# Self-attention maxima added on VectorE, part of the cross-attention mask added on VectorE, and a new order of all engines

## What was changed

The two selecting matmuls of each of the four m steps are gone. The step now transposes the negated maxima alone into PSUM, and VectorE adds them onto the query rows that are still in SBUF from the S step; ScalarE's copy of m is gone. For head groups 0 and 2 of the cross-attention the four mask matmuls are gone; VectorE adds a float mask to the scores from PSUM into a new SBUF tile (two instructions of 480 columns), takes the maxima from that tile, and ScalarE's exponentials read it. The orders of all five lists and the banks are new, and a turn of the loop begins at another place. Of the lists, those of TensorE and VectorE are shown.

```diff
 SCHEDULE = {
     "tensor": """
-        f:av0+1@3 n:xT+3@4 f:m3+1@0 f:av1+1 n:cT+3@1 f:st7+1@6 x:y0+2@0 f:st4+1@6 f:st6+1@2 f:st5+1@4 x:y1+2
-        f:av2+1@4 f:av3+1 x:k0+3@1 f:ot+1@6 x:q0+3@2 g:aoT+1@4 x:k1+3@6 g:logits+1@3 x:k3+3@5 x:dots0+3@6
-        f:hT+2@2 x:q1+3@4 x:v0+3@3 f:qk+2@0 x:dots1+3@4 x:q2+3@6 x:k2+3@3 f:S0+2@1 f:S2+2@2 x:q3+3@0 g:pos+1@1
-        f:S1+2@6 x:dots2+3@2 x:PT0+3@4 x:PT1+3@5 f:sc1+2@6 f:sc2+2@0 x:v1+3@4 x:dots3+3@0 f:sc0+2@2 x:AV0+3@7
-        x:PT2+3@4 x:AV1+3 x:PT3+3@5 f:sc3+2@2 f:S3+2@4 f:m0+2@6 x:AV2+3@5 x:AV3+3 f:sc4+2@2 x:PT4+3@4 f:m1+2@1
-        g:combT+1@0 f:sc5+2@6 f:v+2@4 x:PT5+3@3 f:st0+2@0 x:AV4+3@2 f:st2+2@6 f:m2+2@3 x:AV5+3 f:st3+2@0
-        x:PT7+3@4 f:sc7+2@6 x:PT6+3@5 g:b2+1@3 f:st1+2@0 x:AV6+3@5 x:AV7+3 f:sc6+2@6
+        x:v0+2@6 x:q2+2@0 x:q1+2@2 f:qk+1@5 x:q3+2@2 x:dots2+2@0 g:pos+0@4 f:S0+1@6 f:S2+1@5 x:dots1+2@2
+        f:S3+1@6 x:PT0+2@7 x:k3+2@1 f:S1+1@6 x:PT1+2@5 x:v1+2@7 f:sc1+1@0 f:sc0+1@4 x:dots3+2@2 x:AV0+2@6
+        x:PT2+2@1 f:sc2+1@4 x:PT3+2@0 x:AV1+2 f:m0+1@1 x:AV2+2@7 f:v+1@5 f:sc3+1@0 x:AV3+2 x:PT4+2@4 f:st1+1@2
+        f:m1+1@1 x:PT5+2@0 f:sc4+1@6 x:AV4+2@4 f:st0+1@2 f:st2+1@0 x:AV5+2 g:combT+0@7 x:PT7+2@6 f:sc5+1@2
+        x:PT6+2@5 f:st3+1@0 f:av0+1@7 f:sc6+1@2 f:sc7+1@0 f:av1+1 f:m2+1@6 x:AV6+2@5 x:AV7+2 g:b2+0@0 f:m3+1@4
+        n:xT+3@1 n:cT+3@3 f:st5+1@6 x:y0+2@2 f:st4+1@0 f:st7+1@4 f:st6+1@6 x:y1+2 f:av2+1@0 f:av3+1 x:k1+3@3
+        f:ot+1@6 x:q0+3@0 x:k0+3@4 x:k2+3@1 g:aoT+1@6 x:dots0+3@4 g:logits+1@2 f:hT+2@3
         """,
...
     "vector": """
-        n:xhat+3 f:negmax6+1 x:out_lo2+2 x:out_lo3+2 n:xT_lo+3 n:cT_lo+3 n:stats+4 x:x1+2 x:kT0+3 f:ao+1
-        f:stats+2 x:kT1+3 g:logits+1 f:hs+2 x:kT3+3 x:negmax0+3 f:hT_lo+2 g:router+1 f:qk_lo+2 x:inv0+3
-        x:negmax1+3 f:S2+2 x:inv1+3 x:kT2+3 g:slots+1 x:inv2+3 x:negmax2+3 x:PT1+3 f:negmax2+2 x:inv3+3 x:inv5+3
-        f:negmax1+2 x:negmax3+3 f:negmax0+2 x:inv4+3 x:PT3+3 f:negmax3+2 f:S3+2 x:out_lo0+3 f:negmax4+2 x:inv7+3
-        g:combT+1 f:negmax5+2 x:PT5+3 x:inv6+3 f:v+2 x:out_lo1+3 x:PT7+3 f:negmax7+2 g:resid_b2+1
+        x:negmax0+2 g:logits+0 f:hT_lo+1 g:router+0 f:qk_lo+1 x:inv0+2 x:inv1+2 x:negmax2+2 x:negmax1+2
+        g:slots+0 x:kT3+2 x:PT1+2 x:inv3+2 x:inv2+2 f:negmax1+1 f:negmax0+1 x:negmax3+2 x:inv4+2 f:negmax2+1
+        x:PT3+2 f:m0+1 x:inv5+2 x:inv6+2 x:out_lo0+2 f:negmax3+1 x:inv7+2 x:out_lo1+2 f:m1+1 x:PT5+2 f:negmax4+1
+        f:v+1 g:combT+0 f:negmax5+1 x:PT7+2 f:negmax6+1 f:negmax7+1 x:out_lo2+2 f:m2+1 x:out_lo3+2 f:m3+1
+        g:resid_b2+0 n:xT_lo+3 n:cT_lo+3 n:stats+4 n:xhat+4 x:x1+2 x:kT1+3 f:ao+1 f:stats+2 x:kT0+3 x:kT2+3
+        f:hs+2
         """,
...
+MASKED_ON_VECTOR = (0, 2)
...
+            maskf = sb(att, "maskf", [P, SC, T])
...
+                    nc.vector.tensor_scalar(maskf[:], mf[:], -MASKED, MASKED, ALU.mult, ALU.add).then_inc(prep_v, 1)
...
+            masked = t("masked_dots", [P, 2, 2, SC, 2, T])
...
-                readers |= {f"x:dots{g}": [(scalar_x, f"exp{2 * g}"), (scalar_x, f"exp{2 * g + 1}")] for g in range(4)}
+                readers |= {f"x:dots{g}": [(vector_x, f"masked{g}")] if g in MASKED_ON_VECTOR else
+                            [(scalar_x, f"exp{2 * g}"), (scalar_x, f"exp{2 * g + 1}")] for g in range(4)}
...
-                readers |= {f"f:m{g}": [(scalar_f, f"m{g}")] for g in range(HEAD_GROUPS)}
+                readers |= {f"f:m{g}": [(vector_f, f"m{g}")] for g in range(HEAD_GROUPS)}
...
                     for odd in range(2):
-                        for s in range(SC):
+                        for s in range(SC if g not in MASKED_ON_VECTOR else 0):
...
                             last = nc.tensor.matmul(to[:, at:at + T], qT[r:r + DH, i, s * P:(s + 1) * P], kT[r:r + DH, i, :],
-                                                    start=False, stop=True, skip_group_check=True)
+                                                    start=g in MASKED_ON_VECTOR, stop=True, skip_group_check=True)
                     last.then_inc(tensor_x.sem, tensor_x.one(f"dots{g}"))
...
                 def f_m(b, g):
                     to = tile(b, f"f:m{g}", (vector_f, f"negmax{2 * g}"), (vector_f, f"negmax{2 * g + 1}"))
-                    for part in range(2):
-                        nc.tensor.matmul(to[:, 0:S], sel[32 * g:32 * g + 32, part, :], qkc[32 * g:32 * g + 32, part, 0, :],
-                                         start=part == 0, stop=False, skip_group_check=True)
                     for c in range(SC):
                         last = nc.tensor.matmul(to[:, c * P:(c + 1) * P], fneg[:, c, g, :], identr[:],
-                                                start=False, stop=True, skip_group_check=True)
+                                                start=True, stop=True, skip_group_check=True)
                     last.then_inc(tensor_f.sem, tensor_f.one(f"m{g}"))
                 def f_st(b, p):
                     g = p // 2
-                    to = tile(b, f"f:st{p}", (scalar_f, f"m{g}"))
+                    to = tile(b, f"f:st{p}", (vector_f, f"m{g}"))
                     for c in range(SC):
...
-                        last = nc.scalar.activation(probs[:, g % 2, j % 2, k], tile_of(f"x:dots{g}")[:, at:at + T],
+                        dots = (masked[:, MASKED_ON_VECTOR.index(g) % 2, j % 2, k // 2, k % 2] if g in MASKED_ON_VECTOR
+                                else tile_of(f"x:dots{g}")[:, at:at + T])
+                        last = nc.scalar.activation(probs[:, g % 2, j % 2, k], dots,
                                                     ACT.Exp, bias=negmax[:, j, k:k + 1], accum_out=sums[:, j, k:k + 1])
...
-                def f_m(b, g):
-
-                    wait(act, b, (tensor_f, f"m{g}"), (tensor_f, f"sc{2 * g}"), (tensor_f, f"sc{2 * g + 1}"))
-                    nc.scalar.activation(QK[:, g, 0, :], tile_of(f"f:m{g}")[:, 0:S], ACT.Identity,
-                                         bias=one_col).then_inc(scalar_f.sem, scalar_f.one(f"m{g}"))
...
+                def x_masked(b, g):
+
+                    at, before = MASKED_ON_VECTOR.index(g), {g: prev for g, prev in ((0, (0, 1)), (2, (2, 1)))}[g]
+                    used = [(scalar_x, f"exp{2 * before[0] + k}", before[1]) for k in range(2)]
+                    wait(dve, b, (tensor_x, f"dots{g}"), *used)
+                    to = masked[:, at % 2]
+                    for odd in range(2):
+                        last = nc.vector.tensor_tensor(
+                            to[:, odd], tile_of(f"x:dots{g}")[:, odd * 512:odd * 512 + 4 * T].rearrange("p (s i t) -> p s i t", s=SC, i=2),
+                            maskf[:].unsqueeze(2).to_broadcast([P, SC, 2, T]), ALU.add)
+                    last.then_inc(vector_x.sem, vector_x.one(f"masked{g}"))
+                    wait(dve, b, (vector_x, f"masked{g}"), (scalar_x, f"exp{2 * g}", 1), (scalar_x, f"exp{2 * g + 1}", 1))
+                    nc.vector.tensor_reduce(negmax[:, 2 * g:2 * g + 2], to.rearrange("p o s i t -> p o (s i) t"),
+                                            AX, ALU.max, negate=True).then_inc(vector_x.sem, vector_x.one(f"negmax{g}"))
+
                 def x_negmax(b, g):
+                    if g in MASKED_ON_VECTOR:
+                        return x_masked(b, g)
                     wait(dve, b, (tensor_x, f"dots{g}"), (scalar_x, f"exp{2 * g}", 1), (scalar_x, f"exp{2 * g + 1}", 1))
...
+                def f_m(b, g):
+
+                    wait(dve, b, (tensor_f, f"m{g}"), (tensor_f, f"sc{2 * g}"), (tensor_f, f"sc{2 * g + 1}"))
+                    nc.vector.tensor_tensor(QK[:, g, 0, :], tile_of(f"f:m{g}")[:, 0:S], QK[:, g, 0, :].bitcast(F32),
+                                            ALU.add).then_inc(vector_f.sem, vector_f.one(f"m{g}"))
```

More of the change, by code:

```diff
@@ L69 @@
+        f:m1+1@1 x:PT5+2@0 f:sc4+1@6 x:AV4+2@4 f:st0+1@2 f:st2+1@0 x:AV5+2 g:combT+0@7 x:PT7+2@6 f:sc5+1@2
+        x:PT6+2@5 f:st3+1@0 f:av0+1@7 f:sc6+1@2 f:sc7+1@0 f:av1+1 f:m2+1@6 x:AV6+2@5 x:AV7+2 g:b2+0@0 f:m3+1@4
+        n:xT+3@1 n:cT+3@3 f:st5+1@6 x:y0+2@2 f:st4+1@0 f:st7+1@4 f:st6+1@6 x:y1+2 f:av2+1@0 f:av3+1 x:k1+3@3
+        f:ot+1@6 x:q0+3@0 x:k0+3@4 x:k2+3@1 g:aoT+1@6 x:dots0+3@4 g:logits+1@2 f:hT+2@3
         """,
     "scalar": """
-        x:out_hi2+2 x:out_hi3+2 f:m3+1 f:oT0+1 f:exp7+1 n:cT_hi+3 n:xT_hi+3 f:exp5+1 f:exp4+1 f:exp6+1 f:oT1+1
@@ L72 @@
-        g:aoT+1 x:q0+3 f:hT_hi+2 g:router_exp+1 x:exp1+3 x:q1+3 x:exp0+3 f:qk_hi+2 x:v0+3 x:q2+3 f:S0+2 x:exp2+3
-        x:exp3+3 f:S1+2 x:q3+3 x:PT0+3 x:exp5+3 x:exp4+3 x:v1+3 x:PT2+3 x:out_hi0+3 x:exp7+3 x:exp6+3 f:m0+2
-        x:PT4+3 f:m1+2 x:out_hi1+3 f:exp0+2 f:exp2+2 f:m2+2 f:exp3+2 x:PT6+3 f:exp1+2
+        f:hT_hi+1 x:v0+2 g:router_exp+0 x:exp0+2 x:q2+2 x:q1+2 f:qk_hi+1 x:exp1+2 x:q3+2 f:S0+1 f:S2+1 f:S3+1
+        x:PT0+2 x:exp3+2 x:exp2+2 f:S1+1 x:exp4+2 x:exp5+2 x:v1+2 x:PT2+2 x:exp6+2 x:out_hi0+2 x:exp7+2
@@ L75 @@
+        x:out_hi1+2 x:PT4+2 f:exp1+1 f:exp0+1 f:exp2+1 f:exp3+1 x:PT6+2 x:out_hi2+2 f:oT0+1 x:out_hi3+2
```

(21 more changed lines are left out.)

## The computation

```
xn   = layernorm(x) * gamma + beta
q    = xn @ Wq;  k, v = split(context @ Wkv)            # 16 heads of 64
dots = where(mask, q k^T * 64**-0.5, -inf)              # mask 256 x 120
x    = x + softmax(dots) @ v @ Wo + bo
hs   = layernorm(x)
Q, K, V = hs @ q_w + q_b, hs @ k_w + k_b, hs @ v_w + v_b   # 16 heads of 8
ao   = softmax(Q K^T / sqrt(8)) @ V
mla  = concat(ao, 0) @ o_w + o_b
combine = normalised top 2 of softmax(mla @ router_w + router_b)
x    = x + hs + 0.3 * sum_e combine_e * (gelu(mla @ w1_e + b1_e) @ w2_e + b2_e)
```

## Baseline

| what | before |
|---|---|
| median of three runs | 1295.73 us (1295.57 to 1320.74) |
| profiled execution, its own time | 1296.62 us |
| span of its profile | 1294.8 us |
| TensorE matmuls busy | 1151.4 us (89%) |
| VectorE busy | 824.1 us (64%) |
| ScalarE busy | 705.2 us (54%) |
| GpSimd busy | 368.6 us (28%) |
| TensorE's share of the chain that ended last | 67% |

### Profiler output for the unedited kernel

The page is one execution under the profiler, slowest core; times in us unless marked ns, Lnnn a source line. Parts: engine busy times, 40 slices in busy tenths (PEclk is TensorE's granted clock), DMA queues, the critical chain, the costliest instruction groups (busy, mean ns, idle before and its releaser), DMA issues.

```text
span 1294.8 us, 30014 instructions
## 1 busy us (share of the span) xinstructions
PE 1151.4 (89%) x9660; PEld 916.8 (71%) x9660; DVE 824.1 (64%) x1887; ACT 705.2 (54%) x1954; POOL 368.6 (28%) x421
## 2 busy tenths in 40 slices
PE   3868999999999999999999999999873599999950
PEld 3557787877868778687787877878651488888850
DVE  2235766868567685776867768677552377667636
ACT  2225766657566575665757657576421365656530
POOL 0022214233142331423324233241311043444430
PEclk9979999999999999999999999999955799999985
DMA  8210001010010101101011010100001755555539
GB/s 258 95 48 20 18 4 38 2 35 14 22 35 0 35 6 29 35 0 35 4 31 35 0 35 2 33 25 2 26 17 46 269 155 160 168 152 150 151 115 359
DMA packets 61706, 86.31 MB, mean 67 GB/s; under 512 B 10201, under 2 KB 38753, under 8 KB 61473
## 3 DMA queue, kind: packets, MB, share of 16 engines
q1 hardware_dynamic: 49312, 62.06, 16.0%
q0 software_dynamic: 6848, 17.38, 3.8%
q10 hardware_dynamic: 5504, 6.33, 1.4%
HBM read 56.00 MB, written 29.74 MB: 66 GB/s over the span
## 4 chain that ended last, share of the span: by engine, by line
PE 67%; DMA 9%; DVE 5%; issue 5%; SPq 3%; ACT 2%; POOL 1%; ACTq 1%; DVEq 0%; POOLq 0%
PE bank L164 19%; DMA b_of_block<-b_scratch 7%; PE bank L708 5%; PE bank L728 5%; PE bank L820 5%; PE bank L716 4%; PE bank L682 3%; PE bank L781 3%; PE bank L804 3%; PE moe_bank L164 3%; PE bank L702 2%; PE bank L758 2%; PE bank L793 2%; DMA out<-total 2%; DVE fnegmax L1120 1%
## 5 line engine op out<-in xcount | busy, mean ns | idle before, releaser
L558 POOL TENSOR_TENSOR probs<-probs,invs 128x480 f32<-128x480 f32 x128 | 124.4, 988 | 380.2 <-DVE invs L1062 380.2
L921 ACT ACTIVATE probs<-bank,negmax 128x120 f32<-128x120 f32 x512 | 177.3, 375 | 7.4 <-DVE negmax L1056 6.0
L963 ACT ACTIVATE fprobs<-bank 128x1024 f32<-128x1024 f32 x128 | 127.5, 1025 | 70.8 <-PE bank L804 70.7
L1120 DVE TENSOR_REDUCE fnegmax<-bank 128x4 fp32r<-128x1024 f32 x128 | 155.9, 1219 | 7.6 <-PE bank L781 7.2
L164 PEld LDWEIGHTS moe_bank<-w_parts,gelu_parts 128*128 128x128 f32 x1104 | 137.7, 190 | 18.0 <-DVE gelu_parts L1559 10.3
L164 PE MATMUL moe_bank<-w_parts,gelu_parts 128*128 128x256 f32 x1104 | 146.6, 286 | 3.0 <-DVE gelu_parts L1559 0.6
L921 ACT ACTIVATION_READ_ACCUMULATOR probs<-bank,negmax 128x1 f32 x512 | 113.1, 221 | 0.0
L164 PE MATMUL bank<-xT,wq 128*128 128x256 f32 x768 | 108.4, 291 | 0.0
L1411 POOL DMA_INDIRECT experts_scratch<-expert_out,result_rows x92 | 92.5, 1006 | 31.2 <-issue 30.8
L164 PE MATMUL bank<-wo,outT 128*128 128x256 f32 x768 | 98.7, 284 | 0.7 <-DVE outT L1027 0.7
L164 PEld LDWEIGHTS bank<-xT,wq 128*128 128x128 f32 x768 | 96.0, 191 | 4.0
(11 more groups left out here) (233 smaller groups left out, 2313.2 us busy)
## 6 DMA issues: line engine op xcount, KB each, us to landing
w_raw<-in_L_ffn_w SPq DMA_DIRECT2D x23, 512.0 KB, 4.6
slots_in<-experts_scratch SPq DMA_DIRECT2D x16, 512.0 KB, 6.0
rows_in<-rows_scratch SPq DMA_DIRECT2D x23, 260.0 KB, 2.9
w_raw<-w_scratch SPq DMA_DIRECT2D x23, 256.0 KB, 4.1
w_raw_all<-in_L_ffn_w SPq DMA_DIRECT2D x4, 1024.0 KB, 15.9
x_in_tile<-in_x SPq DMA_DIRECT2D x16, 256.0 KB, 3.1
x_plus_bo<-in_x SPq DMA_DIRECT2D x16, 256.0 KB, 3.8
resid_scratch<-resid SPq DMA_DIRECT2D x16, 256.0 KB, 3.3
```

The source lines that it names most:

```text
L558: nc.gpsimd.tensor_tensor(at, at, invs[:, j].unsqueeze(2).to_broadcast([P, 4, T]), ALU.mult).then_inc(pool_x.sem, pool_x.one(f"probs{j}"))
L921: last = nc.scalar.activation(probs[:, g % 2, j % 2, k], tile_of(f"x:dots{g}")[:, at:at + T], ACT.Exp, bias=negmax[:, j, k:k + 1], accum_o ...
L963: nc.scalar.activation(fprobs[:, q:q + 2].rearrange("p h c s -> p (h c s)"), tile_of(f"f:st{p}")[:], ACT.Exp).then_inc(scalar_f.sem, scala ...
L1120: nc.vector.tensor_reduce(fneg[:, :, g, at:at + 33:32].rearrange("p c i -> p i c"), tile_of(f"f:sc{p}").rearrange("p (i c s) -> p i c s", ...
```

## Measured

Change in run time: -0.64%.

The changed kernel takes 1288.35 us (median; 1287.24 to 1289.91), the kernel before beside it 1297.2 us; the ratio is 0.9936, with a 95% interval of 0.9917 to 0.9955. It is faster by 0.64%, about 8 us, clear of the noise but within 2%, where 28 us were forecast.

The account below looks back on a forecast made before the run. TensorE was taken to bound the attention loop; a batch falling from 54.34 to about 52.3 us saves 25 to 34 us over 15 to 16 batches, likeliest 28, giving 1268 us, range 1253 to 1290.

Parts of the forecast that it names:

- What bounds the loop: Attention loop: TensorE is the bound, busy 54.83 of 55 us; a batch goes from 54.34 to about 52.3 us.
- new waits: Attention loop: waits that the new order of the lists brings, perhaps 0.3 to 0.5 us more a batch.
- The count from start to start: TensorE in the loop: removed mask and selecting matmuls save 2.0 to 2.5 us a batch, of 2.76 us counted.
- that it fits: VectorE in the loop: with the added work it would be busy some 43 of 52 us.
- The eight additions: VectorE in the loop: four additions of 256 columns and four of 480 add about 4.2 us a batch.
- Filling and draining: Ends of the attention loop: they stay about as long, since a batch still passes through some three turns.
- The sum over the batches: Attention loop over 15 to 16 batches: 25 to 34 us less, likeliest 28 us less.
- taking the sum off the base time: Whole kernel: 28 us less gives 1268 us, with no term for the first stage.
- the expert stage: Stage of the experts: untouched by the change.

## Review

### Why the prediction was right about the loop and wrong about the time

The main cause of the measured outcome: the change saved some 30 us in the attention loop, and the changed kernel spent 24 us more in the first stage, because TensorE prepared the experts' weights at the pace of 1.2 GHz to the end, while in the kernel before the clock rose at 36.19 us. That is read from one trace of each; the other executions are sorted by their times. The kernel before is not bound to the higher clock, for half of its executions take the time of the lower one.

- **What bounds the loop: right.** The prediction said that TensorE bounds it and that removed matmuls come straight off a turn. A turn went from 54.34 to 52.33 us, where about 52.3 us and some waits were forecast; TensorE stayed busy 54.97 of 55 us. The forecast of 0.3 to 0.5 us of new waits did not come true. Put back without use, in the changed kernel's own orders (both with the wide weight matmuls first), the removed matmuls brought a turn from 52.28 to 54.08 us, so they are 1.80 of the 2.01 us. The count from start to start, 2.0 to 2.5 us, was a little high. The trace of before could have narrowed it: in two of its four m steps the selecting matmuls run in among other matmuls of 32 rows, and cost next to nothing. TensorE's timeline of one of them (start us, us busy, engine, line, operation):

```profile
531.51 0.50 PE L804 MATMUL bank<-QK 32*128 32x256 f32 x4
531.94 0.65 PE L728 MATMUL bank<-PT,V 120*64 120x256 f32 x4
532.53 0.38 PE L804 MATMUL bank<-QK 32*128 32x256 f32 x2
532.54 0.38 PE L790 MATMUL bank<-qkc,sel 32*128 32x256 f32 x1
532.75 0.28 PE L804 MATMUL bank<-QK 32*128 32x256 f32 x2
532.76 0.28 PE L790 MATMUL bank<-qkc,sel 32*128 32x256 f32 x1
532.97 0.44 PE L793 MATMUL bank<-identr,fnegmax 128*128 128x128 f32 x2
```

  Four matmuls of L804 take 531.94 - 531.51 = 0.43 us alone, and 532.97 - 532.53 = 0.44 us with the two selecting ones (L790) among them. With 0.43 us for the other two steps alone, the estimate is 1.04 + 2 x 0.43 = 1.90 us a turn.
- **VectorE: right that it fits, with a term left out.** The eight additions were sized at 4.2 us a batch and take 4 x 0.652 + 4 x 0.420 = 4.3 us. (In proportion to the 0.68 us for 512 columns they come to 3.9 us; no row before showed the rest.) But over 11 turns VectorE's busy time rose from 426.62 to 458.86 us, only 2.9 us a turn, because the new orders also moved the S steps of two head groups, 2 x 0.748 us, from VectorE to ScalarE. The prediction did not count that. VectorE is busy 43.48 of 55 us, and TensorE does not wait for it.
- **Filling and draining stay as long: right.** From the first transpose to batch 0's projection 0.73 us came in, from batch 15's projection to the experts 1.95 us went away.
- **The sum over the batches: right.** 25 to 34 us were forecast, with 28 as the likeliest; from batch 0 to batch 15 the loop is 29.83 us shorter.
- **The step that failed: taking the sum off the base time.** The prediction took 1295.73 us as the time of the kernel before, subtracted 28, and spoke only of the loop and the expert stage: the first stage stood in the sum at no difference, without a reason. But 1295.73 us is a time of the executions whose first stage got the high clock. Of the three times of before one was 1320.74 us, 25 us longer; the prediction passed over it. The changed kernel's four executions took 1287.24 to 1289.91 us, and its trace shows the loop beginning 23.58 us later, after weight matmuls at half the pace. That term, +23.6 us, was missing from the sum: -29.8 + 23.6, with the smaller terms, leaves -6.7 us between the two traces. The measured 1288.35 us still lies inside the stated 1253 to 1290 us, but by luck: the upper end was not set for anything in the first stage.
- **That it is the clock.** With the wide matmuls of four experts issued back to back, and nothing else changed, the changed kernel took 1272.42 us; in its trace four matmuls of 512 columns take 3.76 us where the granted clock is 0.50 and 1.96 us where it is 1.00. In the changed kernel itself they take 3.76 us throughout; its recorded clock there reads 1.00, so the 1.2 GHz is read from the pace. With narrow and wide matmuls taking turns twice as often, one trace of each kernel keeps the slow pace to the end, no execution comes near the shorter times, and the kernels took 1291.33 and 1322.3 us: the change, with the first stage made equal, is worth 31.0 us, 2.3%.
- **That the program alone does not fix it.** The kernel before shows both times as it stands, in equal numbers: 16 of 32 executions took 1294.6 to 1301.4 us and 16 took 1316.3 to 1325.1 us. The upper group has no trace, but the mean recorded clock of each execution, where it is listed, sorts them: it is 0.940 to 0.944 in the lower group, 0.951 to 0.954 in the upper one, and 0.951 to 0.952 in the changed kernel's four. (The longer executions show the higher mean: with a slow first stage the record reads 1.00 from its start to 110 us, and in the traced kernel before it falls to 0.50 between 75 and 80 us.) The changed kernel, with TensorE resuming 1.4 us later, took 1263.42 us once and 1288.74 to 1290.73 us otherwise. Up to 36 us both programs issue the same matmuls, less than 0.2 us apart.

The Trainium skill, "TensorE: Matmul & The Clock Gate", section "What's actually happening", says that the hardware's observation of TensorE runs freely, that it does not begin anew with a kernel, and that the rise therefore comes at different points from run to run. In kind this agrees with one program having two times here; in size it does not, for the page expects the loss at the rise to be under 1% of a typical kernel, and here the medians of the two groups, 1298.0 and 1319.6 us, are 1.7% apart.

What stays open is how many executions of the changed kernel as it stands get the high clock. Its four had the low one, by one trace and the times of the rest, and the kernel before has both in equal numbers, so four in a row may be chance or a lean of this program. An execution with the high clock should take about 1288.35 - 23.6 = 1265 us, an estimate from the two traces. It also stays open what decides, from one execution to the next, whether the clock rises.

### What to carry to other kernels

Before a gain is taken off a base time, look at every single time of the base: two groups of times mean that two kernels have to be compared within a group, or with the disturbing stage pinned. An edit that makes both sides equally slow in the disputed stage costs little and gives a clean difference. And a stage that alternates narrow and wide matmuls, here 3.3 and 3.6 us of them at 1.2 GHz, may or may not get TensorE's higher clock; unbroken wide work got it in all three traces that had it.

### What the runs showed of the hardware that was not expected

- TensorE ran 57 us without a gap, from 27.66 to 84 us, and its pace stayed that of 1.2 GHz. About half of this time went to one-column matmuls (3.27 us from start to start for 16) and half to 512-column ones (3.56 us for four). In the traced execution of the kernel before, the same matmuls ran at twice the pace after less than 9 us (from 27.49 to 36.19 us).
- Once up, the clock stayed up through the same alternation (24 us in the trace of the kernel before), but with the wide matmuls first it was lost in a block of 80 recorded one-column matmuls that took 12.03 us.
- The granted clock of the records is not to be trusted in the first stage. In the changed kernel it reads 1.00 from 36 to 84 us, where each wide group takes 3.76 us; in the run with wide matmuls first, later in the stage, the same group takes 3.76 us at a recorded 0.50. So the pace is read from the distances between starts. The Trainium skill, "TensorE: Matmul & The Clock Gate", section "Seeing it yourself", warns that recorded clock events on this chip have been seen to be unreliable; these rows agree.

```profile
36.00:84.00 48.00, 48.00 (x141) 32.99 (x139) 2.33 (x2) 4.09 (x7) 0.00 (x0) 1.00 0.09 34
```

These are the windows of the changed kernel in that stretch: TensorE busy 48.00 of 48.00 us, and a granted clock of 1.00 at half the pace.
